# A transformer layer on 8 cores: scaled values kept as 16-bit integers and made bf16 by ScalarE, the first norm spread over three engines, GpSimd's transfers in another order

**Profiler page.** How to read it: one execution, slowest core, us unless ns; L and a number is a source line. 1 busy time by engine, 2 the same in 40 slices (tenths; PEclk the granted TensorE clock), 3 DMA queues, 4 the chain that set the end, 5 groups by cost and what they waited for, 6 DMA issues and landing times.

```text
span 2030.7 us, 31541 instructions; the slowest of 8 cores (2008.2 to 2030.7 us)
## 1 busy us (share of the span) xinstructions
PE 1611.4 (79%) x8450; PEld 733.7 (36%) x8450; DVE 1450.0 (71%) x2012; ACT 1065.1 (52%) x1757; POOL 496.3 (24%) x495
## 2 busy tenths in 40 slices
PE   4998777888888888888888896662766987978987
PEld 1443333333434444344443442221322333433433
DVE  7237777878888777777877881887467768677683
ACT  0101177878878877777877885000452443534522
POOL 3001012121211366666776751221000000000000
PEclk9999899999999999999999998876897998998998
DMA  9957698877878688889999876543100112213123
GB/s 145 200 142 190 169 183 168 198 181 194 207 172 214 145 186 203 177 203 193 199 216 192 190 157 112 203 150 120 68 0 11 37 32 78 63 31 109 29 96 109
DMA packets 268111, 287.94 MB, mean 142 GB/s; under 512 B 168809, under 2 KB 213866, under 8 KB 267434
## 3 DMA queue, kind: packets, MB, share of 16 engines
q1 hardware_dynamic: 237866, 239.79, 48.0%
q0 software_dynamic: 30080, 46.15, 11.9%
HBM read 200.59 MB, written 76.09 MB: 136 GB/s over the span
## 4 chain that ended last, share of the span: by engine, by line
PE 42%; DVE 15%; issue 14%; ACT 11%; DMA 10%; POOL 6%; SPq 1%; ACTq 0%; DVEq 0%; POOLq 0%
PE pss L611 8%; PE pss L592 7%; PE pss L1250 5%; DMA cbuf<-f_d 5%; PE pss L1269 4%; PE psm L635 3%; ACT pt L719 3%; PE psc L635 3%; PE pss L427 3%; ACT hab L1405 3%; POOL sraw L937 2%; ACT h L1339 2%; DVE acc L1418 2%; POOL f_d L943 2%; DVE h L1389 1%
## 5 line engine op out<-in xcount | busy, mean ns | idle before, releaser
L719 ACT ACTIVATE pt<-pss 128x512 bf16<-128x512 f32 x1024 | 588.2, 595 | 151.5 <-PE pss L616 62.5
L798 DVE TENSOR_REDUCE mxc<-pss 128x1 f32<-128x1024 f32 x512 | 618.3, 1217 | 62.0 <-PE pss L592 60.5
L611 PE MATMUL pss<-qm,kb 128*128 128x512 bf16 x1024 | 391.8, 383 | 78.4 <-ACT pt L719 65.4
L592 PE MATMUL pss<-kb,qm 128*128 128x512 bf16 x1024 | 319.3, 382 | 25.9 <-DMA cbuf<-f_d 20.0
L1250 PE MATMUL pss<-xqt,w1q 128*128 128x512 bf16 x1024 | 250.5, 401 | 81.5 <-DVE h L1389 81.5
L1332 ACT ACTIVATE h<-pss,cb,cw 128x512 f32<-128x512 f32 x128 | 98.4, 776 | 293.1 <-PE pss L1250 278.7
L1269 PE MATMUL pss<-w2s,xq 128*128 128x512 fp8e4 x768 | 212.0, 385 | 2.1 <-DVE y L1468 1.6
L635 PE MATMUL psc<-pt,vb 128*128 128x512 bf16 (+3 forms) x696 | 197.2, 327 | 13.1 <-DMA vb<-v_d 9.8
L635 PE MATMUL psm<-pt,vb 128*128 128x512 bf16 (+3 forms) x696 | 197.3, 327 | 3.0 <-issue 2.0
L611 PEld LDWEIGHTS pss<-qm,kb 128*128 128x128 bf16 x1024 | 99.5, 97 | 263.6 <-issue 209.2
L797 DVE COPY sraw<-pss 128x192 f32<-128x192 f32 (+1 forms) x288 | 94.6, 329 | 124.1 <-PE pss L597 70.6
(11 more groups left out here) (160 smaller groups left out, 2187.2 us busy)
## 6 DMA issues: line engine op xcount, KB each, us to landing
wst<-w_in SPq DMA_DIRECT2D x128, 512.0 KB, 6.8
kb<-k_d SPq DMA_DIRECT2D x64, 256.0 KB, 5.5
w2s<-w2q_d SPq DMA_DIRECT2D x64, 256.0 KB, 2.7
f_d<-fbuf POOLq DMA_DIRECT2D x64, 192.0 KB, 5.2
cbuf<-f_d POOLq DMA_DIRECT2D x64, 192.0 KB, 6.1
u_d<-pw SPq DMA_DIRECT2D x64, 192.0 KB, 8.0
xr<-x_in SPq DMA_DIRECT2D x16, 512.0 KB, 3.7
x_d<-xr SPq DMA_DIRECT2D x16, 512.0 KB, 2.6
```

The costliest lines, as they stand in the source:

```text
L592: x = e.matmul(o[:, h * 512:h * 512 + 512], self.qm[:, q:q + 128], self.kb[:, self.kbt(m, hp) + c0:self.kbt(m, hp) + c0 + 512], start=True ...
L611: x = e.matmul(o, self.kb[:, kt:kt + 128], self.qm[:, q:q + 512], start=True, stop=not near)
L719: e.activation(self.pt[:, x % NPT * 512:x % NPT * 512 + 512], self.p2(k), AF.Exp).then_inc(s["p2_act"], 1)
L798: e.reduce_max(self.mxc[:, c:c + 1], self.pss[g % 2][:, :], axis=AX).then_inc(s["mx"], 1)
```

**Starting point.**

| What | us |
|---|---|
| median of 3 runs (lowest to highest) | 2063.74 (2033.27 to 2074.11) |
| the profiled execution: its time, its span on the slowest core | 2032.4, 2030.7 |
| spans of the 8 cores | 2008.2 to 2030.7 |
| busy: TensorE, VectorE, ScalarE, GpSimd | 1611.4, 1450.0, 1065.1, 496.3 |
| 1500 to 2031, VectorE multiply by the scale, 128x1024, x64 | 74.9, 1.211 each |
| 1500 to 2031, ScalarE's norm, 128x1024 f32, x16 | 18.5, 1.227 each |
| GpSimd's 128x1024 f32 to bf16 tensor_scalar (ternary), x64 | 66.8, 1.043 each |
| GpSimd's 128x1024 bias add in the first norm, x16 | 37.4, 2.342 each |

**Computes.**

```python
x = L0_attn_x                                  # (8, 2048, 1024), f32
x = _layernorm(x + _L0_attn_ref(x, ...))       # 16 heads of 64; scores get a term by clipped relative
                                               # position (+-32) for keys, and the context one for values;
                                               # softmax over 2048 keys; out = ctx @ Wo.T + b_o
x = _layernorm(x + _L0_ffn_ref(x, ...))
...
def act_quant(x):                              # per row
    scale = 127.0 / jnp.clip(jnp.max(jnp.abs(x), axis=-1, keepdims=True), 1e-05)
    return jnp.clip(jnp.round(x * scale), -128, 127) / scale
def weight_quant(w):                           # to -1, 0, 1 times one scale
    scale = 1.0 / jnp.clip(jnp.mean(jnp.abs(w)), 1e-05)
    return jnp.clip(jnp.round(w * scale), -1, 1) / scale
...
h = bit_linear(x, w1)                          # 1024 -> 4096, on quantised x and w1
h = depthwise_conv1d(h, conv_w, conv_b)        # 3 taps along the sequence, zero padded
h = jax.nn.silu(h)
return bit_linear(h, w2)                       # 4096 -> 1024, on quantised h and w2
```

**Patch.** In feed forward the product with the scale is written to xqi, int16 in the place of xq2, and ScalarE copies it in place to bf16 (act_cvt) between its evacuations; VectorE's rounding pass is gone. In the first norm ScalarE normalises and scales, GpSimd subtracts the rounding constant and multiplies (gp_xq), VectorE works a tile ahead, and there are five xr buffers in place of three. In attention GpSimd's transfers and its add on the band stand elsewhere between the ternary tiles.

```diff
@@ -127,9 +127,9 @@
         self.bob = at("bob", D, F32)
         self.wo = at("wo", KC * D, BF16)
         top[:] = RE, RF
-        self.xr = at("xr", 3 * D, F32)
+        self.xr = at("xr", 5 * D, F32)
         self.xq = at("xq", 2 * D, BF16)
-        self.qtmp = at("qtmp", D, F32)
+        self.qtmp = at("qtmp", 2 * D, F32)
 
 
         top[:] = RC, RD
@@ -138,6 +138,8 @@
         self.y3 = at("y3", 4 * D, F32)
         top[:] = RA, RB
         self.xq2 = at("xq2", HC * 512, BF16)
+        top[:] = RA, RB
+        self.xqi = at("xqi", HC * 512, mybir.dt.int16)
         top[:] = RB, RC
         self.xqt = at("xqt", KC * S, BF16)
         top[:] = RD, RE
@@ -912,19 +914,16 @@
             if self.tern_at(n, 0):
                 self.gp_ternary(e, i)
                 i += 1
-            if self.tern_at(n, 1):
-                self.gp_ternary(e, i)
-                i += 1
             if n + 2 < NP:
                 self.gp_rel_back(e, n + 2)
-            for j in range(2, 4):
+            for j in range(1, 4):
                 if self.tern_at(n, j):
                     self.gp_ternary(e, i)
                     i += 1
+            if n + 1 < NP:
+                self.gp_eband(e, n + 1)
             if n + 3 < NP:
                 self.gp_rel_out(e, n + 3)
-            if n + 1 < NP:
-                self.gp_eband(e, n + 1)
         assert i == 64
 
     def gp_eband(self, e, m):
@@ -1095,10 +1094,25 @@
                         in_=bass.AP(self.wo_in, i * 256 * D, [[D, 128], [128 * D, 2], [1, D]])
                         ).then_inc(s["wo_in"], 16)
         e.wait_ge(s["bo_in"], 16)
-        for tt in range(NT):
-            x = self.xr[:, tt % 3 * D: tt % 3 * D + D]
-            e.wait_ge(s["xr_in%d" % (tt % 3)], 16 * (tt // 3 + 1))
-            e.tensor_add(x, x, self.bob[:, :]).then_inc(s["xb"], 1)
+        for tt in range(NT + 4):
+            if tt < NT:
+                x = self.xt1(tt)
+                e.wait_ge(s["xr_in%d" % (tt % 5)], 16 * (tt // 5 + 1))
+                e.tensor_add(x, x, self.bob[:, :]).then_inc(s["xb"], 1)
+            if tt >= 4:
+                self.gp_xq(e, tt - 4)
+
+    def gp_xq(self, e, tt):
+
+        s, c = self.sem, tt % 2 * 24
+        e.wait_ge(s["qr"], tt + 1)
+        if tt >= 2:
+            e.wait_ge(s["xqt%d" % (tt % 2)], 16 * (tt // 2))
+        e.tensor_scalar(self.xq[:, tt % 2 * D: tt % 2 * D + D], self.qtmp[:, tt % 2 * D: tt % 2 * D + D],
+                        -RND_C, self.st[:, c + 18:c + 19], ALU.add, ALU.mult).then_inc(s["xqr"], 1)
+
+    def xt1(self, tt):
+        return self.xr[:, tt % 5 * D: tt % 5 * D + D]
 
     def sp_oproj(self, e):
         s = self.sem
@@ -1108,6 +1122,9 @@
             e.dma_start(out=self.xr[:, tt * D:(tt + 1) * D],
                         in_=self.x_in[tt * 128:(tt + 1) * 128, :]).then_inc(s["xr_in%d" % tt], 16)
         e.wait_ge(s["nrm"], NP)
+        for tt in range(3, 5):
+            e.dma_start(out=self.xr[:, tt * D:(tt + 1) * D],
+                        in_=self.x_in[tt * 128:(tt + 1) * 128, :]).then_inc(s["xr_in%d" % tt], 16)
         e.dma_start(out=self.cw[:, :], in_=self.cw_in[:, :]).then_inc(s["cwb_in"], 16)
         e.dma_start(out=self.cb[:, :], in_=self.cb_in[:, :]).then_inc(s["cwb_in"], 16)
         for m in range(2):
@@ -1116,16 +1133,16 @@
             e.dma_start(out=self.w1q[:, i * 8192:(i + 1) * 8192],
                         in_=self.w1q_d[:, i * 8192:(i + 1) * 8192]).then_inc(s["w1q_in"], 16)
         for tt in range(NT):
-            e.wait_ge(s["n1"], 9 * tt + 6)
+            e.wait_ge(s["xn"], tt + 1)
             e.dma_start(out=self.x1_d[tt * 128:(tt + 1) * 128, :],
-                        in_=self.xr[:, tt % 3 * D: tt % 3 * D + D]).then_inc(s["x1_out%d" % (tt % 3)], 16)
-            e.wait_ge(s["n1"], 9 * tt + 9)
+                        in_=self.xt1(tt)).then_inc(s["x1_out%d" % (tt % 5)], 16)
+            e.wait_ge(s["xqr"], tt + 1)
             e.dma_start(out=self.xqt[:, :].rearrange("p (k t) -> p k t", t=S)[:, :, tt * 128:(tt + 1) * 128],
                         in_=self.xq[:, tt % 2 * D: tt % 2 * D + D], transpose=True).then_inc(s["xqt%d" % (tt % 2)], 16)
-            if tt + 3 < NT:
-                e.wait_ge(s["x1_out%d" % (tt % 3)], 16 * (tt // 3 + 1))
-                e.dma_start(out=self.xr[:, tt % 3 * D: tt % 3 * D + D],
-                            in_=self.x_in[(tt + 3) * 128:(tt + 4) * 128, :]).then_inc(s["xr_in%d" % (tt % 3)], 16)
+            if tt + 5 < NT:
+                e.wait_ge(s["x1_out%d" % (tt % 5)], 16 * (tt // 5 + 1))
+                e.dma_start(out=self.xt1(tt),
+                            in_=self.x_in[(tt + 5) * 128:(tt + 6) * 128, :]).then_inc(s["xr_in%d" % (tt % 5)], 16)
 
     def pe_oproj(self, e):
         s = self.sem
@@ -1142,42 +1159,77 @@
                                  start=(kc == 0), stop=(kc == KC - 1))
             m.then_inc(s["o_ps"], 1)
 
+    def dve_n1a(self, e, tt):
+
+        s, st, c, x = self.sem, self.st, tt % 2 * 24, self.xt1(tt)
+        e.wait_ge(s["o_ps"], tt + 1)
+        e.wait_ge(s["xb"], tt + 1)
+        e.tensor_add(x, self.pss[tt % 3][:, :], x).then_inc(s["z"], 1)
+        e.wait_ge(s["z"], tt + 1)
+        e.bn_stats(st[:, c:c + 6], x[:, 0:512])
+        e.bn_stats(st[:, c + 6:c + 12], x[:, 512:1024]).then_inc(s["na"], 1)
+        e.wait_ge(s["na"], 2 * tt + 1)
+        if tt >= 2:
+            e.wait_ge(s["xn"], tt - 1)
+        e.bn_aggr(st[:, c + 12:c + 14], st[:, c:c + 12].rearrange("p (a c) -> p a c", c=6)).then_inc(s["na"], 1)
+
+    def dve_n1b(self, e, tt):
+
+        s, st, c = self.sem, self.st, tt % 2 * 24
+        e.wait_ge(s["sd1"], tt + 1)
+        e.reciprocal(st[:, c + 14:c + 15], st[:, c + 20:c + 21]).then_inc(s["nb"], 1)
+        e.wait_ge(s["nb"], 2 * tt + 1)
+        e.scalar_tensor_tensor(st[:, c + 21:c + 22], st[:, c + 12:c + 13], -1.0, st[:, c + 14:c + 15],
+                               ALU.mult, ALU.mult).then_inc(s["nb"], 1)
+
+    def dve_n1c(self, e, tt):
+
+        s, st, c, x = self.sem, self.st, tt % 2 * 24, self.xt1(tt)
+        k = 4 * tt
+        e.wait_ge(s["xn"], tt + 1)
+        if tt >= 2:
+            e.wait_ge(s["xqr"], tt - 1)
+        e.tensor_reduce(st[:, c + 15:c + 16], x, axis=AX, op=ALU.max,
+                        apply_absolute_value=True).then_inc(s["nc"], 1)
+        e.wait_ge(s["nc"], k + 1)
+        e.tensor_scalar(st[:, c + 16:c + 17], st[:, c + 15:c + 16], 1e-5, None, ALU.max).then_inc(s["nc"], 1)
+        e.wait_ge(s["nc"], k + 2)
+        e.reciprocal(st[:, c + 17:c + 18], st[:, c + 16:c + 17])
+        e.tensor_scalar(st[:, c + 18:c + 19], st[:, c + 16:c + 17], self.sw[:, 4:5], None,
+                        ALU.mult).then_inc(s["nc"], 1)
+        e.wait_ge(s["nc"], k + 3)
+        e.tensor_scalar(st[:, c + 19:c + 20], st[:, c + 17:c + 18], 127.0, None, ALU.mult).then_inc(s["nc"], 1)
+
     def dve_norm1(self, e):
+        for tt in range(NT + 1):
+            if tt < NT:
+                self.dve_n1a(e, tt)
+            if tt:
+                self.dve_n1c(e, tt - 1)
+            if tt < NT:
+                self.dve_n1b(e, tt)
+
+    def act_norm1(self, e):
         s, st = self.sem, self.st
-        for tt in range(NT):
-            x = self.xr[:, tt % 3 * D: tt % 3 * D + D]
-            q = self.xq[:, tt % 2 * D: tt % 2 * D + D]
-            k = 9 * tt
-            e.wait_ge(s["o_ps"], tt + 1)
-            e.wait_ge(s["xb"], tt + 1)
-            e.tensor_add(x, self.pss[tt % 3][:, :], x).then_inc(s["z"], 1)
-            e.wait_ge(s["z"], tt + 1)
-            e.bn_stats(st[:, 0:6], x[:, 0:512])
-            e.bn_stats(st[:, 6:12], x[:, 512:1024]).then_inc(s["n1"], 1)
-            e.wait_ge(s["n1"], k + 1)
-            e.bn_aggr(st[:, 12:14], st[:, 0:12].rearrange("p (a c) -> p a c", c=6)).then_inc(s["n1"], 1)
-            e.wait_ge(s["n1"], k + 2)
-            e.wait_ge(s["sd1"], tt + 1)
-            e.reciprocal(st[:, 14:15], st[:, 20:21]).then_inc(s["n1"], 1)
-            e.wait_ge(s["n1"], k + 3)
-            e.tensor_scalar(x, x, st[:, 12:13], st[:, 14:15], ALU.subtract, ALU.mult).then_inc(s["n1"], 1)
-            e.wait_ge(s["n1"], k + 4)
-            e.tensor_reduce(st[:, 15:16], x, axis=AX, op=ALU.max,
-                            apply_absolute_value=True).then_inc(s["n1"], 1)
-            e.wait_ge(s["n1"], k + 5)
-            e.tensor_scalar(st[:, 16:17], st[:, 15:16], 1e-5, None, ALU.max).then_inc(s["n1"], 1)
-            e.wait_ge(s["n1"], k + 6)
-            e.reciprocal(st[:, 17:18], st[:, 16:17])
-            e.tensor_scalar(st[:, 18:19], st[:, 16:17], self.sw[:, 4:5], None, ALU.mult).then_inc(s["n1"], 1)
-            e.wait_ge(s["n1"], k + 7)
-            e.tensor_scalar(st[:, 19:20], st[:, 17:18], 127.0, None, ALU.mult).then_inc(s["sc1"], 1)
-            e.wait_ge(s["sc1"], tt + 1)
-            e.tensor_scalar(self.qtmp[:, :], x, st[:, 19:20], RND_C, ALU.mult, ALU.add).then_inc(s["n1"], 1)
-            e.wait_ge(s["n1"], k + 8)
-            if tt >= 2:
```

(66 more changed lines are left out.)

**Effect.** The kernel now needs 1.4% less time.

| | before | changed |
|---|---|---|
| median of 4 runs, us | 2052.2 (2033.27 to 2074.11) | 2008.53 (2001.45 to 2011.18) |
| ratio of the two, 95% interval | | 0.9857 (0.9824 to 0.989) |
| profiled execution: time, span of the slowest core | 2032.4, 2030.7 | 2009.85, 2008.1 |
| busy: TensorE, VectorE, ScalarE, GpSimd | 1611.4, 1450.0, 1065.1, 496.3 | 1601.8, 1403.9, 1166.1, 517.2 |

This one stands for some 29 us of 2033, 1.4%: the interval is clear of 1, but the gain is under half of the forecast 68 and lies within the 2% that the forecast gave a chance of 0.17.

The account below looks back on a forecast made before the run. Each of three successive stages was taken as bound by a different late thing: attention by waits on GpSimd, first norm by VectorE, feed forward by VectorE's rounding. 2033 less 20, 25 and 25 gives about 1965 us, 8 in 10 within 1925 to 2015.

Parts of the forecast that it names:

- all three terms: Attention about 20 us less, first norm 25 less, feed forward 25 less, from 2033 to about 1965 us.
- a ring of product, transpose, load and add: First norm: load of tile tt+5 waits on tile tt's transpose and GpSimd's product; about 8.5 us a turn, 11 turns.
- First norm, forecast 25 us: First norm: about 94 us of turns and 20 us of head and tail replace 142.
- the last four tiles, which the forecast let escape: First norm: the loop binds 11 turns; the first five tiles and the last four are not bound by it.
- Feed forward, forecast 25 us: Feed forward: VectorE's 41.1 us rounding pass goes to ScalarE; 25 gained, the rest hidden or lost to delayed evacuations.
- The forecast's gain in the tail: Feed forward: the rounding pass stood ahead of VectorE's convolution in the tail too; no separate size given.
- Attention, forecast 20 us: Attention: most of TensorE's 20.0 us band wait gained, little of ScalarE's 58.2 us wait for GpSimd's add.
- The forecast's first step: Attention: the band's back transfer passes one ternary tile, so most of TensorE's 20.0 us wait for cbuf goes.
- the silent one: Attention: GpSimd's add no longer waits for the outgoing transfer; no cost to VectorE was mentioned or priced.
- The rival: Norm's loop takes back its gain, ScalarE's in-order conversions stall the convolution like VectorE: 2020 us; no chance of its own.

**Why the gain was less than half of the forecast.**

The forecast was 68 us less (20 from attention, 25 from the first norm, 25 from feed forward, on 2033 us), a time of 1965 us. The kernel was 29 us faster at a ratio of 0.9857, 2008.5 us; a repetition on another chip gave 0.9798. The time lies inside the stated range of 1925 to 2015, but only by the width of that range: all three terms were too large, and the first had no gain at all in the kernel's own two profiles.

The main cause: each of three gains ran into something that the forecast had priced too low or not at all. In attention GpSimd's add, started at once, held up VectorE; making it wait 0.65 us took 17 to 20 us out of the first 14 blocks. In the first norm a ring of product, transpose, load and add took 9.4 us a turn where 8.5 were forecast; opening it by one tile took 37 us out of the stage. In feed forward at most 21 of the 41.1 us of rounding were exposed, and ScalarE's conversions gave 7 to 8 of those back. What the change did gain came from the first norm and feed forward: with the order of GpSimd's work in attention put back, and only those two parts changed, the kernel was still 24 us faster (ratio 0.988), and the stages show 10 and 13 to 14 us. By stage, mean of 8 cores of the two profiles, attention took 3 us more, the norm 10 less and feed forward 13 less; the average core gained 20 us.

- **First norm, forecast 25 us, measured 10.** The forecast saw that the load of tile tt+5 would hang on GpSimd's product of tile tt and that product on the bias add of the tile before, and priced a turn at 8.5 us (its four durations add up to 8.2). It measured 9.4 on the core read, 9.65 over all: transpose issue 1.24, load 4.58 from issue to the add's start and not the 3.64 of before, add 2.34, product 1.13. Eleven turns at 0.9 are 10 of the missing 15 us. The other 5 are the tail from the start of VectorE's last add to the first f1 matmul, 24 us where it was 19; the last four tiles, which the forecast let escape, did not. The mis-sized term is the load, taken over from a stage whose queue looked otherwise: now the store of the next tile is issued right behind it, and the stores went from 2.6 to 5.1 us. That the store is what stretched the load is only argued; no run took it away. That the ring binds the stage was shown by forming the product one tile earlier: pitch 5.8 us, the stage 116 us in place of 153, the kernel 1948.5 us against 2030.6 on the same chip. A turn of the ring is longer than the 9.1 us a tile that the stage took before, so the pipelining won only at its first tiles: VectorE's adds of the first six tiles follow one another by 5.3 to 6.1 us where it was 9.1 to 9.7, then by 8.2, and the last nine by 9.4 to 9.9. The largest part of what this change could bring was left in that ring.

- **Feed forward, forecast 25 us, measured 13.** The forecast knew that part of the 41.1 us of rounding is hidden and took 25 as exposed. With the rounding left out altogether, on either engine, feed forward took 580.6 us where it was 601.5: at most 21 us are exposed. The conversions on ScalarE, 1.05 us each and in order with its evacuations, give 7 to 8 of them back (588 us). The mis-sized term is the exposed share. It shows by step: with four column groups to a step, steps 0 and 2 of the third block shortened by 1.4 and 2.9 us, step 1 grew by 0.9, and step 3 stayed at 14.8 to 14.9 us; in the second block step 0 shortened by 4.5 us and step 2 by 2.5, steps 1 and 3 by nothing. The forecast's gain in the tail, after the last evacuation, did not come either: 95.0 us before, 95.9 after.

- **Attention, forecast 20 us, measured nothing in two profiles and some 20 by comparison on one chip.** The forecast's first step held: TensorE's wait for the band's return was gone (18.2 us to 0.1 in 700 to 1200 us, mean of 8 cores), and so was most of ScalarE's wait for the add (58.2 us to between 2 and 17, by core). Two things took its place. The step that failed is the silent one, that GpSimd's add could be moved up at no cost to VectorE. The add waits for VectorE's reduction of the maxima, and when it starts at once it meets VectorE's cast and subtraction of 8 columns, which then last 1.49 and 1.33 us, not 0.19 and 0.20, in 14 blocks. TensorE pays for it: its wait for VectorE's maxima went from 4.2 to 18.6 us. Letting the add wait for those two gave a kernel of 1963.9 us against 2030.6 (ratio 0.9674), that wait fell to 8.1 us, and the first 14 blocks took 432 us where they had 449 to 452 on the same chip (449 to 461 in all five profiles with the add at once): 17 to 20 us, the same size as the whole forecast term. With the add so delayed attention took 933 us in these 31 blocks, and 975 with the old order on the same chip: the new order was worth twice the forecast once the collision was gone. The Trainium skill, page "SBUF — State Buffer", section "Who interferes with whom", says that VectorE and GpSimd share one pair of ports, held by one of them for a whole instruction, and that a cast in a two-port mode and a tensor_tensor with both inputs in SBUF contend with GpSimd for it. The trace agrees with that rule: the add starts 0.02 us ahead of the cast, and the cast lasts 1.49 us, the add 1.46. The other thing is a wait for ut, the transposed exponentials of the band, 18 to 35 us in 700 to 1200 us (mean of 8 cores 27.8). It went when three of four weight loads in a block were issued later in the sync queue (steps 10, 13 and 14, not 5, 10 and 13), but a wait for the band came back (14.6 us). The average core then gained 12 us, the kernel's timed ratio did not move (0.9797 and 0.9798).

- **What stays open.** On one chip the later 17 blocks took 503 us with the new order and 525 with the old. In its first profile and in one on another chip the changed kernel shows 519 and 517. Why is not settled; the wait for ut was 7 us shorter where these blocks took 503, which would be half of it at most. By the timed ratios (0.988 with the old order, 0.9857 and 0.9798 with the new, on three sets of runs, whose intervals overlap) the new order is worth between nothing and some 16 us, by the comparison on one chip some 20. No run both delayed GpSimd's add and formed its product one tile earlier, so that these gains add up is not shown.

- **The rival** that was named, the ring and ScalarE in order taking back everything, said 2020 us: too dark by 11 us in time, but its ring is what kept the norm at 153 us, and conversions in order cost 7 to 8 us. It did not have the collision in attention either.

**What to carry to other kernels.**

When work goes to another engine to shorten a pitch, write down the ring it closes (result, transfer, buffer, next input) with every issue and landing in it, and compare one turn with the old pitch before counting busy time; here one tile more of slack was worth 37 us and cost no work. An operation that starts at the same signal as another engine's short operations can stretch those to its own length, here from 0.19 to 1.49 us: look at what else the signal releases. And work taken off an engine is worth only what stood late in the step that it ran in, which a table of step lengths shows better than the group's total idle time.

**What the runs showed that was not expected.**

- VectorE operations on 8 columns took 1.49 and 1.33 us beside a GpSimd add of 1.49 us, 0.19 and 0.20 without it, and making GpSimd wait 0.65 us won 17 to 20 us in 14 blocks.
- A 512 KB load took 4.58 us from issue to use with a store of the same size issued 0.6 us behind it, and 3.64 where the store had been issued 4.4 us ahead of it (means of all cores 4.75 and 3.93); no run separated the two.
- With the same instructions in attention, blocks 14 to 30 took 503 us in profiles on one chip and 517 to 519 in two others; a difference of that size between two profiles needs a control on the same chip.
- With the weight loads of attention issued later the slowest core, the metric, was no faster, while the mean of the 8 cores was 12 us faster over five executions.
